# Layer 1's edge logits: leaky ReLU split into a linear part and max(x, 0), with all one-hots made by GpSimd

## The diff under test

Since leaky(x) = 0.2 x + 0.8 max(x, 0), a logit is the sum of 0.2 x·att, which is linear in x_l, x_r and the edge's attributes, and of max(x, 0)·(0.8 att). The linear part of x_l is computed per node and stored in four extra columns of the table's rows (264 wide instead of 256). That of x_r is the same for all edges of a destination; it is left out of the edges' logits and taken off the self loops' logits. That of the edge's attributes comes from four extra columns of the weights, by four small products of TensorE for each batch (`lead`). VectorE's second operation becomes max(x, 0) times 0.8 att; a new one, `lean`, puts the linear parts into a 65th column per head, and the sum over channels runs over 65 columns. GpSimd's products by `att` are gone from the loop, and it makes all four one-hots of a batch in place of two. In the node stage GpSimd multiplies x_l and x_r by 0.2 att and VectorE sums the products. A batch's record buffer is released in `vector_late` instead of `vector_middle`.

```diff
@@ Gather
-        for k in range(BATCH // 2):
+        for k in range(BATCH):
             ins = eng.tensor_scalar(at(self.onehot[b], k, P), self.net.columns[:, :], self.column(b, self.placed.near, k),
                                     None, ALU.is_equal)
         ins.then_inc(self.hot_ready, 1)
-    def hot_half(self, eng, q, i, b):
...
@@ gat_edges, TensorE
-                if UNITS > 1:
-                    pe.wait_ge(g.half_ready, q + 1)
...
+                ins = logits.lead(pe, q, b) or ins
                 ins.then_inc(spread_top, 1)
@@ L1Logits
-               (2, lambda q, i, b: self.multiply(pool, q)))
...
+        for k in range(2):
+            dve.tensor_scalar(at(self.att_bent, k, D), self.att[:, :], 1.0 - self.SLOPE, None, ALU.mult).then_inc(self.lin_step, 1)
         dve.wait_ge(self.loaded, 16)
+        dve.scalar_tensor_tensor(self.att_we[:, :], self.we[:, 0:D], self.SLOPE, self.att[0:16, :], ALU.mult, ALU.mult).then_inc(self.lin_step, 1)
+        dve.wait_ge(self.lin_step, 3)
+        dve.tensor_reduce(self.we[:, D:D + HEADS], self.att_we[:, :].rearrange("p (h c) -> p h c", c=CHANNELS), AX.X, ALU.add)\
+            .then_inc(self.lin_step, 1)
...
+    def lead(self, pe, q, b):
...
+        for m in range(BATCH):
+            ins = pe.matmul(at(self.ps_lin, m, HEADS), at(self.attrT[(b + 1) % RING], m, P), self.we_parts[:, D:D + HEADS],
+                            start=True, stop=True)
+        return ins
...
     def bend(self, dve, q, k):
-        e = self.e[k][:, :]
+        e = self.of_heads(k)[:, :, 0:CHANNELS]
         dve.wait_ge(self.x_read, q * TWO + TWO + k + 1)
-        dve.scalar_tensor_tensor(e, e, self.SLOPE, e, ALU.mult, ALU.max).then_inc(self.bent, 1)
+        dve.scalar_tensor_tensor(e, e, 0.0, self.att_bent[:, :].rearrange("p (h c) -> p h c", c=CHANNELS), ALU.max, ALU.mult)\
+            .then_inc(self.bent, 1)
...
-    def multiply(self, pool, q):
-        pool.wait_ge(self.bent, q * TWO + TWO)
...
-            pool.tensor_tensor(e, e, self.att[:, :].unsqueeze(1).to_broadcast([P, 2, D]), ALU.mult).then_inc(self.times_att, 1)
+    def lean(self, dve, q, b):
...
+        last = self.e[:, :].rearrange("p (m h c) -> p m h c", m=BATCH, h=HEADS)[:, :, :, CHANNELS]
+        dve.tensor_tensor(last, tiled(self.ps_lin, HEADS), tiled(self.g.rows[b][:, :], self.g.width)[:, :, D:D + HEADS], ALU.add)\
+            .then_inc(self.leaned, 1)
+
+    def vector_late(self, dve, q, i, b):
+        self.lean(dve, q, b)
+        dve.wait_ge(self.leaned, q + 1)
+        dve.sem_inc(self.g.rec_free, 1)
         for k in range(TWO):
-            dve.wait_ge(self.times_att, q * TWO + k + 1)
-            dve.tensor_reduce(at(self.logit[b], k, 8), self.e[k][:, :].rearrange("p (h c) -> p h c", c=64), AX.X, ALU.add)\
-                .then_inc(self.logit_ready, 1)
+            dve.wait_ge(self.bent, q * TWO + k + 1)
+            dve.tensor_reduce(at(self.logit[b], k, 2 * HEADS), self.of_heads(k), AX.X, ALU.add).then_inc(self.logit_ready, 1)
@@ l1_nodes
+            def multiply(t, i, k):
...
+                pool.tensor_tensor(prod[k][:, 0:D], xl[:, bass.ds(t * ROW, D)], slope_att[:, :], ALU.mult)
+                pool.tensor_tensor(prod[k][:, D:2 * D], at(xr, t, D), slope_att[:, :], ALU.mult).then_inc(multiplied, 1)
...
+            def lean(t, i, k):
+                dve.wait_ge(multiplied, t + 1)
+                dve.tensor_reduce(xl[:, bass.ds(t * ROW + D, 2 * H)], prod[k][:, :].rearrange("p (h c) -> p h c", c=C), AX.X, ALU.add)\
+                    .then_inc(lin_ready, 1)
...
-                   (3, reduce), (2, join_left), ring=UN, total=NT)
+                   (3, reduce), (2, join_left), (4, lean), ring=UN, total=NT)
```

More of the change, by code:

```diff
@@ L965, in __init__ @@
         self.hot_ready = s.sem("hot_ready")
-        self.half_ready = s.sem("half_ready")
         self.rows_loaded = [s.sem(f"rows_loaded{b}") for b in range(RING)]
@@ L3063, in gat_edges @@
         dve_tick = s.sem("dve_tick")
-        logits = logits_of(s, g, ps_x, nodehot, logit, logit_ready, nodehot_ready)
+        logits = logits_of(s, g, ps_x, ps_tops[:, 2 * KH:3 * KH], spread_top, nodehot, logit, logit_ready, nodehot_ready)
         block = ctx.enter_context(nc.Block())
@@ L3266, in _ @@
             skewed(act, (3, shrinks), (3, weigh), (0, turn), (4, flush))
+HEADS, CHANNELS = 4, 64
+ROW = D + 2 * HEADS
 class L1Logits:
@@ L3275, with __init__ @@
     by_pair = True
-    def __init__(self, net, xr, att, s, g, ps_x, nodehot, logit, logit_ready, nodehot_ready):
+    def __init__(self, net, xr, att, s, g, ps_x, ps_lin, spread_top, nodehot, logit, logit_ready, nodehot_ready):
         self.net, self.xr, self.att, self.g = net, xr, att, g
         self.ps_x, self.nodehot, self.logit, self.logit_ready, self.nodehot_ready = ps_x, nodehot, logit, logit_ready, nodehot_ready
-        self.we = s.sb("we", [16, D])
-        self.we_part = [s.sb(f"we_part{n}", [16, D], BF16) for n in range(3)]
-        self.we_parts = s.sb("we_parts", [P, D], BF16)
+        self.ps_lin, self.spread_top = ps_lin, spread_top
+        self.first_led = s.sem("first_led")
+        self.we = s.sb("we", [16, D + HEADS])
+        self.we_part = [s.sb(f"we_part{n}", [16, D + HEADS], BF16) for n in range(3)]
+        self.we_parts = s.sb("we_parts", [P, D + HEADS], BF16)
         self.attrT = [s.sb(f"attrT{b}", [P, BATCH * P], BF16) for b in range(RING)]
-        self.e = [s.sb(f"e{k}", [P, 2 * D]) for k in range(TWO)]
+        self.att_we = s.sb("att_we", [16, D])
+        self.att_bent = s.sb("att_bent", [P, 2 * D])
+        self.e = s.sb("e", [P, BATCH * HEADS * (CHANNELS + 1)])
         self.loaded = s.sem("we_loaded")
@@ L3291, in __init__ @@
         self.bent = s.sem("bent")
-        self.times_att = s.sem("times_att")
+        self.leaned = s.sem("leaned")
+        self.lin_step = s.sem("lin_step")
         self.tick = s.sem("e_tick")
@@ L3296, in load @@
     def load(self, sp):
-        sp.dma_start(self.we[:, :], self.net.a["L1_gnn_W_e"]).then_inc(self.loaded, 16)
+        sp.dma_start(self.we[:, 0:D], self.net.a["L1_gnn_W_e"]).then_inc(self.loaded, 16)
         sp.wait_ge(self.split_step, 5)
@@ L3305, in gather @@
     def gather(self, pool):
-        skewed(pool, (0, lambda q, i, b: self.g.hot_tiles(pool, q, i, b, self.pool_tick)), (0, lambda q, i, b: self.g.gather_batch(pool, q, b)),
-               (2, lambda q, i, b: self.multiply(pool, q)))
+        skewed(pool, (0, lambda q, i, b: self.g.hot_tiles(pool, q, i, b, self.pool_tick)), (0, lambda q, i, b: self.g.gather_batch(pool, q, b)))
     def find(self, dve, q, i, b):
@@ L3312, in hot @@
     def hot(self, dve, q, i, b):
-        self.g.hot_half(dve, q, i, b)
+        pass
     def start_vector(self, dve):
@@ L3317, in start_vector @@
         dve.sem_inc(self.g.rec_free, RING)
+        for k in range(2):
+            dve.tensor_scalar(at(self.att_bent, k, D), self.att[:, :], 1.0 - self.SLOPE, None, ALU.mult).then_inc(self.lin_step, 1)
         dve.wait_ge(self.loaded, 16)
+        dve.scalar_tensor_tensor(self.att_we[:, :], self.we[:, 0:D], self.SLOPE, self.att[0:16, :], ALU.mult, ALU.mult).then_inc(self.lin_step, 1)
+        dve.wait_ge(self.lin_step, 3)
+        dve.tensor_reduce(self.we[:, D:D + HEADS], self.att_we[:, :].rearrange("p (h c) -> p h c", c=CHANNELS), AX.X, ALU.add)\
+            .then_inc(self.lin_step, 1)
+        dve.wait_ge(self.lin_step, 4)
         for n in range(3):
@@ L3346, in tensor, with of_heads, by_tile @@
                 pe.matmul(out, at(self.nodehot[b], 2 * k + m, P), at(self.xr, self.block[k], D), start=True, stop=False)
-                ins = pe.matmul(out, at(self.attrT[b], 2 * k + m, P), self.we_parts[:, :], start=False, stop=True)
+                ins = pe.matmul(out, at(self.attrT[b], 2 * k + m, P), self.we_parts[:, 0:D], start=False, stop=True)
             ins.then_inc(self.sums, 1)
+        if isinstance(q, int) and q == 0:
+            self.lead(pe, -1, RING - 1).then_inc(self.first_led, 1)
+    def lead(self, pe, q, b):
+        if isinstance(q, int) and q == NB - 1:
+            return None
+        for m in range(BATCH):
+            ins = pe.matmul(at(self.ps_lin, m, HEADS), at(self.attrT[(b + 1) % RING], m, P), self.we_parts[:, D:D + HEADS],
+                            start=True, stop=True)
+        return ins
     def vector_steps(self):
         return self.vector_early, self.vector_middle, self.vector_late, self.find, self.hot
+    def of_heads(self, k):
+        return at(self.e, k, 2 * HEADS * (CHANNELS + 1)).rearrange("p (h c) -> p h c", c=CHANNELS + 1)
     def join(self, dve, q, b, k):
+        def by_tile(ap):
+            return ap.rearrange("p (m h c) -> p m h c", m=2, h=HEADS)
         dve.wait_ge(self.sums, q * TWO + k + 1)
-        dve.tensor_tensor(self.e[k][:, :], self.ps_x[:, k, 0:2 * D], at(self.g.rows[b], k, 2 * D), ALU.add).then_inc(self.x_read, 1)
+        out = by_tile(at(self.e, k, 2 * HEADS * (CHANNELS + 1)))[:, :, :, 0:CHANNELS]
```

(78 more changed lines are left out.)

## The program it belongs to

```python
x_l = (x @ W_l + b_l).reshape(N, H, C)
x_r = (x @ W_r + b_r).reshape(N, H, C)
e = x_l[src] + x_r[dst] + (ea @ W_e).reshape(-1, H, C)
e = jnp.where(e > 0, e, NEG_SLOPE * e)          # NEG_SLOPE = 0.2
logits = jnp.einsum('ehc,hc->eh', e, att)
m = jax.ops.segment_max(logits, dst, num_segments=N)
a = jnp.exp(logits - m[dst])
denom = jax.ops.segment_sum(a, dst, num_segments=N)
alpha = a / denom[dst]
out = jax.ops.segment_sum(x_l[src] * alpha[..., None], dst, num_segments=N)
```

## Where the time went without the edit

| | before |
|---|---|
| median of three runs | 6599.27 us |
| the profiled execution: time, span | 6604.11 us, 6602.2 us |
| VectorE (DVE) busy | 4291.8 us, 65% of the span |
| TensorE (PE) busy | 4976.5 us, 75% |
| GpSimd (POOL) busy | 3069.5 us, 46% |
| layer 1's node stage, about 2252 to 2387 us | |
| layer 1's edge loop, about 2389 to 3475 us | |
| 2800 to 3000 us, inside the loop: DVE / PE / POOL busy | 187.45 / 173.54 / 163.31 us of 200 |
| granted TensorE clock in that stretch | 1.00 |

### One profiled run, no edit

The page is one execution under the profiler, slowest core; times in us unless marked ns, Lnnn a source line. Parts: engine busy times, 40 slices in busy tenths (PEclk is TensorE's granted clock), DMA queues, the critical chain, the costliest instruction groups (busy, mean ns, idle before and its releaser), DMA issues. The chain is left out here.

```text
span 6602.2 us, 121404 instructions
## 1 busy us (share of the span) xinstructions
PE 4976.5 (75%) x25835; PEld 3743.8 (57%) x25900; DVE 4291.8 (65%) x13483; ACT 2699.2 (41%) x7737; POOL 3069.5 (46%) x3707
## 2 busy tenths in 40 slices
PE   5730899994574478888883899949989997888594
PEld 4520676673443356666662666625656775666484
DVE  7771788884685679999996777743432114888613
ACT  0010677773114336666662111114523332788421
POOL 2777777776474048888870111043210000777212
PEclk7565999997696689999995999969988998999697
DMA  9221444455586222222232555533410001666363
GB/s 340 54 66 42 118 120 120 121 118 102 124 242 159 64 57 69 68 68 69 68 60 74 171 188 189 170 105 114 136 56 15 14 10 47 160 161 160 74 188 110
DMA packets 845518, 724.26 MB, mean 110 GB/s; under 512 B 404456, under 2 KB 750962, under 8 KB 844962
## 3 DMA queue, kind: packets, MB, share of 16 engines
q1 hardware_dynamic: 589612, 364.61, 19.7%
q0 software_dynamic: 119056, 282.67, 16.1%
q10 hardware_dynamic: 136678, 75.06, 3.8%
HBM read 520.38 MB, written 201.60 MB: 109 GB/s over the span
## 5 line engine op out<-in xcount | busy, mean ns | idle before, releaser
L992 POOL DMA_INDIRECT l3e_rows<-table,l3e_idx x440 | 434.1, 987 | 788.7 <-DVE l3e_idx L1014 660.4
L992 POOL DMA_INDIRECT l0e_rows<-table,l0e_idx x440 | 436.9, 993 | 121.0 <-issue 99.4
L992 POOL DMA_INDIRECT l1e_rows<-table,l1e_idx x440 | 429.6, 976 | 121.3 <-issue 121.3
L3247 ACT ACTIVATE l1e_weighted<-l1e_rows,l1e_power 128x64 f32<-128x64 f32 x1760 | 463.0, 334 | 16.6 <-ACT l1e_power L3238 11.6
L765 POOL DMA_INDIRECT records_by_src<-l0n_rec_src,l0n_pos_at_src x390 | 397.8, 1020 | 115.4 <-issue 108.8
L1270 PE MATMUL l0e_ps_w<-l0e_wf,l0e_hidT 128*128 128x256 f32 x1760 | 410.6, 387 | 0.3 <-PE l0e_ps_s L1281 0.3
L1270 PEld LDWEIGHTS l0e_ps_w<-l0e_wf,l0e_hidT 128*128 128x128 f32 x1760 | 326.8, 191 | 123.7 <-issue 84.0
L2075 DVE SCALAR_TENSOR_TENSOR net_x<-l2fe_ps_y,l2f_mix,net_x 128x256 f32 x200 | 96.7, 484 | 425.5 <-PE l2fe_ps_y L2002 364.7
L3188 PE MATMUL l1e_ps_row<-net_ident,l1e_logit 128*128 128x128 f32 x1760 | 277.1, 281 | 127.5 <-DVE l1e_logit L3383 126.0
L2038 ACT ACTIVATE l2fe_hT<-l2fe_ps_h,l2fe_own,l2fe_own 128x320 f32<-128x320 f32 x320 | 197.4, 617 | 314.4 <-PE l2fe_ps_h L1990 314.4
L2625 ACT ACTIVATE l1fg_hT<-l1fg_ps_h,l1fg_b_cols 128x256 f32<-128x256 f32 x256 | 107.3, 470 | 526.3 <-PE l1fg_ps_h L2568 526.3
(11 more groups left out here) (811 smaller groups left out, 14912.0 us busy)
## 6 DMA issues: line engine op xcount, KB each, us to landing
counts<-l1f_total ACTq DMA_DIRECT2D x272, 128.0 KB, 4.5
l1fg_w_in<-in_L_ffn_W SPq DMA_DIRECT2D x32, 1024.0 KB
l1fg_w_out<-in_L_ffn_W SPq DMA_DIRECT2D x32, 1024.0 KB, 5.6
records_by_dst<-l0n_blank_dst SPq DMA_DIRECT2D x1, 32560.0 KB, 93.3
l3e_rec<-records_by_dst SPq DMA_DIRECT2D x110, 296.0 KB, 3.4
l2d_counts<-counts SPq DMA_DIRECT2D x208, 128.0 KB, 2.5
l2d_counts<-counts POOLq DMA_DIRECT2D x192, 128.0 KB, 2.8
l3fg_w_in<-in_L_ffn_w SPq DMA_DIRECT2D x16, 1024.0 KB, 5.2
```

The costliest lines, as they stand in the source:

```text
L992: pool.indirect_dma_start(at(self.rows[b], k, self.width), None, self.table, bass.IndirectOffsetOnAxis(self.idx[b][:, k:k + 1], 0)).then_i ...
L3247: act.activation(out[:, h, 0:each], g.rows[b][:, lo:lo + each], ACT.Copy, scale=power[b][:, m * heads + h:m * heads + h + 1])
```

## On the chip

The edit cost 0.51% of the run time.

| | before | after |
|---|---|---|
| median of five runs | 6601.91 us (6598.04 to 6610.45) | 6638.49 us (6631.02 to 6641.08) |
| after / before | | 1.0051, 95% interval 1.0036 to 1.0066 |
| the profiled execution's span | 6602.2 us | 6639.2 us |
| edge loop, one turn of VectorE | 9.71 us | 10.03 us |

A forecast was written before the change was run, and what follows sets the result against it. It took TensorE's chain to set one stretch of each edge-loop batch, with work outside it costing in full. Terms 16 - 10 + 4 + 5 = +15 us gave 6614 us, between 6578 and 6640.

The forecast's parts named there:

- VectorE's one-hots and its wait for GpSimd lie inside TensorE's chain: Layer 1's edge loop, first reduction to first maximum (1.85 us): taking both off VectorE wins only 0.05 us a batch.
- The new sum costs 0.2 us a batch: Edge loop, before the first reduction: the sum of 16 columns costs 0.2 us with its wait, estimated from a 0.172 us operation.
- The loop's term: Edge loop, 110 batches: the new sum's cost less the stretch's gain, 110 x (0.20 - 0.05) = 16 us lost.
- GpSimd's first products at the loop's start go: Edge loop's start: VectorE's 10.2 us wait for GpSimd's products, which stand behind gathers, goes, -10 us.
- The node stage's new reductions mostly fall into its wait for TensorE: Node stage, 25 tiles: reductions of some 0.6 us each, 15 us, against 18.7 us of VectorE's waiting for TensorE: +4 us.
- The guess of 5 us for preparation and the late last store: Before the edge loop: longer preparation and the late last store add 5 us, a guess.
- The strongest way to the other side: Edge loop: if TensorE's chain ends earlier than modelled, 0.42 us a batch comes back, 46 us instead of 5, about 6573 us.

## Review

### Why the prediction was right, and where its size was off

The main cause: the change took work off VectorE in a stretch of each batch where a chain through TensorE sets the time (1.90 us before, 1.88 us after, from the first reduction of logits to the first maximum), and put a new operation, the sum of the linear parts, in front of that stretch, where it costs in full. The rest of VectorE's turn went from 7.81 to 8.15 us. Over the loop that was 36.0 us more from the first reduction to the last, and the kernel went from 6601.91 to 6638.49 us.

- *VectorE's one-hots and its wait for GpSimd lie inside TensorE's chain, so taking them off wins almost nothing (0.05 us a batch).* Right. With only these two taken off the kernel before (the products by `att` left out, so that its logits are plain sums), 45.7 us of work and 36.9 us of idle time in front of the reductions (34.8 of it waiting for GpSimd), it took 6595.97 instead of 6605.46 us, and 72.3 us of waits for TensorE appeared. With half of the one-hots put back on VectorE in the changed kernel it took 6638.11 us, no more than without. The stretch itself won 0.03 us.
- *The new sum costs 0.2 us a batch.* Too little. This is the step that was mis-sized. The sum itself takes 0.180 us, near its neighbour of 0.172 us, but the reduction that reads it starts 0.31 to 0.35 us after the sum began (0.33 in the mean), and the part of the turn outside the stretch grew by 0.34 us. The prediction took the price from an operation whose reader starts 0.20 us after it, in the kernel before:

```profile
2818.14 0.17 DVE L3130 TENSOR_TENSOR l1e_ps_top<-l1e_logit,l1e_ps_top 128x16 f32<-128x16 f32 x1
...
2818.34 0.17 DVE L3133 TENSOR_SCALAR l1e_power<-l1e_ps_top 128x16 f32<-128x16 f32 x1
```

  The loop's term was +16 us, 110 x (0.20 - 0.05); measured it was +36 us. With the sum moved behind the reductions, where VectorE waits anyway, the kernel took 6610.08 us, 28 us less with the same operations and with TensorE's four added products and the wider rows still there, and the part outside the stretch went back from 8.15 to 7.82 us.
- *GpSimd's first products at the loop's start go: -10 us.* Right: -9.5 us from first join to first reduction.
- *The node stage's new reductions mostly fall into its wait for TensorE: +4 us.* Right: 2.9 us over 24 tiles, while that wait fell from 18.7 to 8.1 us. The guess of 5 us for preparation and the late last store was small: the loop's first join came 11.9 us later, 9.0 us beside these 2.9. Of the 9.0, 5.4 us are the store, which follows the last x_l by 5.9 us instead of 0.5, and 1.3 us lie where the preparation stands. For the other 2.3 us the prediction had nothing: 1.0 us is GpSimd's two added one-hots, which stand in front of its first gather, and by 1.3 us the stage's first x_l was later, which among the six profiled executions started anywhere from 2278.9 to 2284.7 us.
- *In sum +15 us, 6614 us, between 6578 and 6640.* Measured +36.6 us: the direction held, and the time lies only 1.5 us under the upper end of the range, as the new sum cost 20 us more than its term. The four measured parts give 36.0 - 9.5 + 2.9 + 9.0 = 38.4 us at the loop's last reduction; the profiled spans differ by 37.0 us.
- *The strongest way to the other side: TensorE's chain ends earlier than its modelled ends say.* It doesn't: in the kernel after, where VectorE waits for it each time, the first maximum starts 0.18 us behind the modelled end of the masking product (2818.10 + 0.38 = 2818.48, then 2818.66; 0.17 to 0.19 us in the 70 batches between 2600 and 3300 us). The Trainium skill's page "Perfetto Trace Analysis", section "Tensor Engine Instruction (MATMUL, LD_WEIGHTS)", says that such an end is estimated from the instruction's size, and that PSUM's acknowledgement of the write and the semaphore come behind it; the trace agrees, with these 0.18 us.

The busy share pointed the wrong way: VectorE was busy for 187.45 us of 200 in the loop and GpSimd for 163.31, and after the change VectorE was busy for 178.25 us and the loop slower. The Trainium skill's page "Perfetto Trace Analysis", section "Identifying the Most-Contended Engine", ranks VectorE by the share of time it is occupied and tells to optimise the most occupied engine first; here 45.7 us of work and 36.9 us of waits taken off that engine bought 9.5 us. What told it here was the wait that appeared, 0.57 us in front of a batch's first maximum, ended by TensorE's masking product.

The strongest sign came from the order of steps alone. With the joins of the second pair moved behind the two reductions, into the wait, the changed kernel took 6557.43 us, 0.9925 (0.9908 to 0.9941) of the kernel before. So the change did make room on VectorE, and the order in which VectorE runs its steps left that room empty. The same order was not tried in the kernel before, so how much of the gain needs the change is not shown.

One difference is left between the time and the loop. Moving the new sum gave back 0.31 us of VectorE's turn, 110 x 0.31 = 34 us, and the loop from the first reduction to the last is 33.9 us shorter, but the median only 28 us. The part of the kernel behind the loop's last reduction differs by 5.8 us between these two profiled executions (3130.9 and 3136.7 us), and the ten runs with the sum moved lie between 6604.39 and 6617.31 us. So 6 us are within what varies from run to run, and no cause for them is shown.

### What to carry to other kernels

Before work is taken off the busiest engine, look whether it stands between an operation whose result goes out to another engine and the operation that waits for it to come back; while it fits into that round trip it is free already, and only what stands outside counts. If such a change leaves a wait, reorder independent steps into it before judging the change. Price a small new operation by the time from its start to the start of the one that reads it, taken from a pair of the same kind in the trace.

### What the runs showed of the hardware

On VectorE a wait for its own result in front did not cost the same everywhere. In the kernel after, over 110 batches, idle time was 15.0 us in front of the raising of the maxima, which reads what the maxima just wrote to SBUF (0.14 us each), and 16.7 us in front of the reductions, which read what the new sum just wrote to SBUF too (0.15 us for each batch); in front of the operation that reads the differences just written to PSUM it was 3.8 us (0.035 us each).

```profile
L3104 DVE SCALAR_TENSOR_TENSOR l1e_top<-l1e_top,l1e_fresh,l1e_tile_top 128x4 f32<-128x4 f32 x110 | 24.6, 223 | 15.0 <-DVE l1e_tile_top L3096 0.2
...
L3124 DVE TENSOR_SCALAR l1e_power<-l1e_ps_top 128x16 f32<-128x16 f32 x110 | 19.1, 174 | 3.8
```

That the memory written makes the difference was not tried by itself.
